# Layer-2 router without GpSimd, and expert-layer ends, norms and logits by halves of the batches

## What was changed

The router of layer 2 drops the operations for kept secondary experts (`keep`, `kept_w`, GpSimd's `weights_that_stay`). The diagonal of the similarity is 0.5 in place of 1, and the expert's own place counts as a candidate of the lowest rank, so one search settles both cases. The logits are read from PSUM without a copy, except in layer 3. VectorE multiplies the stored gate and up, in `weigh`. GpSimd makes the low weights of `early` chunks and then waits for the router's weights. Layer 1 now does 2 chunks ahead, layer 2 does 5 (4 of them before the weights). Last chunks do both halves of `gu` before any `down`. Layer results are copied by ScalarE as each half is done; norms, transposes, logits, layer 2's projections and layer 3's first scores follow by halves. The diff, cut to its core:

```diff
-FFN1 = Ffn("l1", "n4", 8, 2, 8)
-FFN2 = Ffn("l2", "n6", 32, 8, 24, ahead=4)
-FFN3 = Ffn("l3", "n8", 32, 2, 4, gated=False, ahead=3)
+FFN1 = Ffn("l1", "n4", 8, 2, 8, ahead=2, early=2)
+FFN2 = Ffn("l2", "n6", 32, 8, 24, ahead=5, early=4)
+FFN3 = Ffn("l3", "n8", 32, 2, 4, gated=False, ahead=3, early=3)
...
+TURN_AT = {"n5": (5, 7, 1, 3), "n7": (4, 5, 6, 7)}
...
+        def halves_of(f, c, k, part):
 
             a, z = ((0, f.cols), (f.cols, f.cols + D))[part]
-            if part and isinstance(c, int) and c < f.ahead:
-                return kept[c]
-            return both[k][:, a:z]
+            hi, lo = whi[k], wlo[k]
+            if isinstance(c, int) and c < f.early:
+                if f is FFN1:
+                    if part:
+                        hi, lo = wide[0]
+                        a, z = D * c, D * c + D
+                elif c >= 2:
+                    hi, lo = wide[c - 2]
+                elif part:
+                    hi, lo = thin[c]
+                    a, z = 0, D
+            return hi[:, a:z], lo[:, a:z]
...
-                step(1, 1)
-                for c in range(f.ahead):
-                    if f.gated:
-                        gated_products(f, c)
-                    if c + 2 <= min(f.ahead, f.C - 1):
-                        step(c + 2, c % 2)
-                    if f is FFN2 and c == 1:
-                        weights_that_stay()
+                for c in range(1, f.early):
+                    step(c, c % 2)
+                if f.early:
+                    pool.wait_ge(sem("r_wrep"), n + 1)
+                for c in range(max(f.early, 1), min(f.ahead + 1, f.C)):
+                    step(c, c % 2)
                 f.loop(pool, step, f.ahead + 1)
-
-            def gated_products(f, c):
-
-                for hf in range(2):
-                    wait_register("ffn_silu", 2 * f.base + 2 * c + (hf + 1))
-                    t = stored[f.index][2 * c + hf]
-                    pool.tensor_tensor(t, t, sg[hf][:, :], ALU.mult).then_inc(sem("ffn_stored"), 1)
-
-            def weights_that_stay():
-
-                pool.wait_ge(sem("l2r_kept"), 1)
-                sec = oh.rearrange("q (b k e) -> q b k e", b=B, k=8)[:, :, 4:8, :]
-                t = stay.rearrange("q (b j e) -> q b j e", b=B, j=4)
-                kept = rsel.rearrange("q (b e) -> q b e", b=B)
-                ch.link(pool.tensor_tensor(t, sec, kept_w.unsqueeze(3).broadcast_to([Q, B, 4, 32]), ALU.mult))
-                ch.link(pool.tensor_tensor(t[:, :, 0:2, :], t[:, :, 0:2, :], t[:, :, 2:4, :], ALU.add))
-                ch.link(pool.tensor_tensor(kept, t[:, :, 0, :], t[:, :, 1, :], ALU.add))
-                pool.tensor_tensor(kept, kept, rw.rearrange("q (b e) -> q b e", b=B), ALU.add).then_inc(sem("l2r_stay"), 1)
...
+            pool.wait_ge(sem("xnT"), xnT_count("n7") - 2)
+            for b in range(2):
+                stage_queries("l3a", xnT, b, b)
             pool.wait_ge(sem("xnT"), xnT_count("n7"))
-
-            with pool.Fori(0, B // 2) as i:
+            with pool.Fori(1, B // 2) as i:
...
+                for c in range(f.early):
                     store(f, c)
                     if r == "l2r" and c == 0:
                         act.wait_ge(sem("l2r_secT"), 1)
                         for j in range(2):
                             act.activation(secT[:, j * HT:(j + 1) * HT], ps[:, 5 + j, 0:HT], ACT.Copy).then_inc(sem("l2r_secT_sb"), 1)
+                if f.ahead:
+                    for c in range(f.early, min(f.ahead + 1, f.C)):
+                        next_weights(f, c)
...
+            def next_weights(f, c):
                 for part in range(2):
-                    weights_high(f, (1, 16), 1, part)
+                    weights_high(f, (c, 16 * (c // 2 + 1)), c % 2, part)
+
+            def early_weights(f):
+                for c in range(1, f.early):
+                    next_weights(f, c)
 
             def store(f, c):
 
                 for hf in range(2):
                     act.wait_ge(sem(f.name + "_gu_done"), 2 * c + hf + 1)
-                    t = stored[f.index][2 * c + hf]
+                    n = 2 * c + hf
                     if f.gated:
-                        act.activation(t, ps[:, 2 * hf + 1, 0:HT], ACT.Copy)
-                        if c:
-                            act.wait_ge(sem("ffn_stored"), 2 * c + hf - 1)
-                        act.activation(sg[hf][:, :], ps[:, 2 * hf, 0:HT], ACT.Silu).then_inc(sem("ffn_silu"), 1)
+                        act.activation(stored[f.index][2 * n + 1], ps[:, 2 * hf + 1, 0:HT], ACT.Copy)
+                        act.activation(stored[f.index][2 * n], ps[:, 2 * hf, 0:HT], ACT.Silu).then_inc(sem("ffn_silu"), 1)
                     else:
-                        act.activation(t, ps[:, 2 * hf, 0:HT], ACT.Copy).then_inc(sem("ffn_silu"), 1)
-                if c + 2 <= min(f.ahead, f.C - 1):
-                    for part in range(2):
-                        weights_high(f, (c + 2, 16 * (c // 2 + 2)), c % 2, part)
+                        act.activation(stored[f.index][n], ps[:, 2 * hf, 0:HT], ACT.Copy).then_inc(sem("ffn_silu"), 1)
...
-                for m in range(DM):
-                    act.wait_ge(sem(f.name + "_down_done"), 2 * f.C)
-                    act.activation(yT[:, m, 0:HT], ps[:, 4 + 2 * m, 0:HT], ACT.Copy).then_inc(sem("ffn_yT"), 1)
+                for hf in range(2):
+                    act.wait_ge(sem(f.name + "_down_done"), 2 * f.C - 1 + hf)
+                    for m in range(DM):
+                        act.activation(yT[:, m, hf * HT:(hf + 1) * HT], ps[:, 4 + 2 * m + hf, 0:HT], ACT.Copy)\
+                            .then_inc(sem("ffn_yT"), 1)
...
             def router(name, r, f, n):
-                pe.wait_ge(sem("xnT"), xnT_count(name))
                 for b in range(B):
+                    if b % 4 == 0:
+                        transposes(name, b // 4)
+                        pe.wait_ge(sem("xnT"), xnT_count(name) - 2 + b // 2)
                     for m in range(DM):
                         last = mm(ps[0:Q, 4, b * f.E:(b + 1) * f.E], xnT[:, m, b * Q:(b + 1) * Q], gate[n][:, m, :], m == 0, m == DM - 1)
...
+                    if isinstance(c, int) and c == f.C - 1:
+                        gu(c, k, 1)
+                        for hf in range(2):
+                            down(c - 1, 1 - k, hf, c == 1)
+                        return
...
+                def both(c):
                     gu(c, c % 2, 0)
                     if r == "l2r" and c == 1:
                         similar()
                     gu(c, c % 2, 1)
+
+                if not f.ahead:
+                    step(0, 0)
+                for c in range(f.early):
+                    both(c)
                 weight_rows(r)
-                if f.ahead:
-                    for hf in range(2):
-                        gu(f.ahead, f.ahead % 2, hf)
+                for c in range(f.early, f.ahead):
+                    both(c)
+                if f.early == f.ahead and f.ahead:
+                    both(f.ahead)
...
+                    if c == 0 and f.early < f.ahead:
+                        both(f.ahead)
...
+            for hf in range(2):
+                transposes("n5", hf)
+                pe.wait_ge(sem("xnT"), xnT_count("n5") - 2 + 2 * hf)
+                for w in range(2):
+                    for e in range(DM):
                         for m in range(DM):
                             last = mm(ps[:, 4 * w + 2 * e + hf, 0:HT], wqkv[:, w, m, e * 128:e * 128 + 128],
                                       xnT[:, m, hf * HT:(hf + 1) * HT], m == 0, m == DM - 1)
-                last.then_inc(sem("l2_proj"), 1)
+                    last.then_inc(sem("l2_proj"), 1)
...
+            transposes("n7", 0)
+            single("l3a", False, lambda: transposes("n7", 1))
...
-                link(dve.tensor_copy(rl[:, 0:B * E], ps[0:Q, 4, 0:B * E]))
-                link(dve.tensor_reduce(rmx, v3(rl), AX.X, ALU.max))
-                dve.tensor_tensor(v3(rp), v3(rl), bc(rmx.unsqueeze(2), [Q, B, E]), ALU.subtract).then_inc(sem("r_shift"), 1)
+                logits = ps[0:Q, 4, 0:B * E].rearrange("q (b e) -> q b e", b=B)
+                if r == "l3r":
+                    add(dve.tensor_copy(rl[:, 0:B * E], ps[0:Q, 4, 0:B * E]))
+                link(dve.tensor_reduce(rmx, logits, AX.X, ALU.max))
+                dve.tensor_tensor(v3(rp), logits, bc(rmx.unsqueeze(2), [Q, B, E]), ALU.subtract).then_inc(sem("r_shift"), 1)
...
-                    add(dve.tensor_scalar(rank_of, iota[:, 0:4], -1.0, 4.0, ALU.mult, ALU.add))
+                    add(dve.tensor_scalar(rank_of, iota[:, 0:4], -2.0, 8.0, ALU.mult, ALU.add))
...
-                    add(dve.tensor_scalar(far_of, rank, 0.0, FAR, ALU.is_equal, ALU.mult))
+                    link(dve.tensor_tensor(v4(ranked), o[:, :, 4:8, :], by_expert(v3(rank)), ALU.add))
+                    add(dve.tensor_scalar(far_of, ranked, 0.0, FAR, ALU.is_equal, ALU.mult))
...
```

(143 more changed lines are left out.)

6 lines of the change are left out of this document (removed).

## What the kernel has to compute

```python
x = x + _L2_xattn_ref(_layernorm(x, axis=-1), ...)
x = x + _L2_ffn_ref(_layernorm(x, axis=-1), ...)
...
router_logits = x @ gate_weight.T
router_probs = jax.nn.softmax(router_logits.astype(jnp.float32), axis=-1).astype(router_logits.dtype)
router_top_value, router_indices = jax.lax.top_k(router_probs, K)
routing_weights = router_top_value / jnp.clip(jnp.sum(router_top_value, axis=-1, keepdims=True), 1e-12, None)
sim = similarity.astype(jnp.float32)
sim = sim.at[jnp.arange(E), jnp.arange(E)].set(1.0)
prim = router_indices[:, :Ssel]
sec = router_indices[:, Ssel:]
sim_cand = sim[sec[:, :, None], prim[:, None, :]]
best_sim = jnp.max(sim_cand, axis=-1)
best_i = jnp.argmax(sim_cand, axis=-1)
prim_rep = jnp.broadcast_to(prim[:, None, :], sim_cand.shape)
best_primary = jnp.take_along_axis(prim_rep, best_i[..., None], axis=-1)[..., 0]
new_sec = jnp.where(best_sim < THRESHOLD, sec, best_primary) if THRESHOLD > 0.0 else best_primary
...
def expert_step(y, params):
    wgu, wd, cw = params
    gu = x @ wgu.T
    g, u = jnp.split(gu, 2, axis=-1)
    h = jax.nn.silu(g) * u
    y = y + h @ wd.T * cw[:, None]
    return (y, None)
```

## The kernel as it stood

| | us |
|---|---|
| median of 3 runs | 1161.68 (1157.91 to 1161.9) |
| profiled execution, own time | 1153.92 |
| its span | 1152.2 |
| TensorE (PE) busy in the span | 1007.6 (87%) |
| VectorE (DVE) busy | 804.5 (70%) |
| ScalarE (ACT) busy | 520.7 (45%) |
| GpSimd (POOL) busy | 304.7 (26%) |

### Its profile

One profiled execution on the slowest core, in us unless ns is written; L12 is line 12 of the kernel. 1 busy time (PEld: TensorE's weight loads), 2 busy tenths in 40 slices (PEclk: granted clock), 3 DMA queues, 4 the chain that ended last, 5 costly groups with the idle time before them and its releaser, 6 DMA issues.

```text
span 1152.2 us, 25777 instructions
## 1 busy us (share of the span) xinstructions
PE 1007.6 (87%) x8924; PEld 806.4 (70%) x8924; DVE 804.5 (70%) x1453; ACT 520.7 (45%) x1202; POOL 304.7 (26%) x460
## 2 busy tenths in 40 slices
PE   0498999996998999999988979998689999699986
PEld 0287999996566667776778855666679999456575
DVE  6997787887877788888835554443956555587744
ACT  1046656662466677777744312322434444233332
POOL 1124333332322343233333210003713233101030
PEclk9998999998599999999979989997989999899979
DMA  9656677761288699888511706981101215087400
GB/s 311 214 178 161 195 225 213 197 194 41 39 156 157 140 179 189 166 166 178 100 43 45 222 31 228 328 280 31 42 15 55 68 55 188 21 308 280 152 19 28
DMA packets 54867, 168.16 MB, mean 146 GB/s; under 512 B 10849, under 2 KB 29567, under 8 KB 49695
## 3 DMA queue, kind: packets, MB, share of 16 engines
q1 hardware_dynamic: 54816, 167.50, 53.3%
HBM read 145.77 MB, written 21.71 MB: 145 GB/s over the span
## 4 chain that ended last, share of the span: by engine, by line
PE 73%; DVE 15%; issue 4%; POOL 4%; ACT 2%; DMA 1%; SPq 0%; DVEq 0%; POOLq 0%; ACTq 0%
PE ps L1003 69%; POOL sb_wlo L571 3%; DVE sb_mx L1736 2%; PE ps L1334 2%; DVE sb_hlo L1617 1%; DMA sb_arena<-in_ctxP 1%; DVE sb_sg L1594 1%; DVE sb_stat L1382 1%; DVE sb_xnT L1435 1%; ACT sb_sg L833 1%; DVE sb_x L1666 1%; PE ps L1048 1%; PE ps L1170 1%; DVE sb_arena L1568 1%; POOL sb_rstd L559 0%
## 5 line engine op out<-in xcount | busy, mean ns | idle before, releaser
L1736 DVE TENSOR_REDUCE sb_mx<-ps 100x1 f32<-100x482 f32 x384 | 228.4, 652 | 41.3 <-PE ps L1003 34.5
L571 POOL TENSOR_TENSOR sb_wlo<-sb_wraw,sb_whi 128x512 fp32r<-128x512 f32 (+1 forms) x115 | 132.2, 1152 | 267.2 <-DVE sb_hlo L1617 189.2
L1003 PE MATMUL ps<-sb_arena 128*100 128x256 f32 (+10 forms) x660 | 188.7, 434 | 6.2 <-DVE sb_arena L1784 3.7
L1003 PE MATMUL ps<-sb_xhi,sb_whi 128*128 128x400 f32 x472 | 171.6, 364 | 8.2 <-DVE sb_hb L1601 3.0
L1003 PE MATMUL ps<-sb_xlo,sb_whi 128*128 128x400 f32 x472 | 168.3, 357 | 0.0
L1003 PE MATMUL ps<-sb_xhi,sb_wlo 128*128 128x400 f32 x472 | 167.4, 355 | 0.0
L1003 PEld LDWEIGHTS ps<-sb_arena 128*100 128x100 f32 (+4 forms) x660 | 106.8, 170 | 79.4 <-issue 52.4
L1003 PE MATMUL ps<-sb_tail,sb_arena 97*128 97x100 bf16 (+3 forms) x2304 | 135.3, 225 | 3.9 <-issue 3.8
L1003 PEld LDWEIGHTS ps<-sb_tail,sb_arena 97*128 97x128 bf16 (+3 forms) x2304 | 106.3, 101 | 39.7 <-issue 24.6
L1594 DVE TENSOR_TENSOR sb_sg<-sb_sg,sb_Wb 128x400 f32<-128x400 f32 x100 | 65.0, 650 | 98.7 <-ACT sb_sg L833 95.5
L833 ACT ACTIVATE sb_sg<-ps 128x400 f32<-128x400 f32 x102 | 51.6, 505 | 159.4 <-PE ps L1003 159.4
(11 more groups left out here) (224 smaller groups left out, 1694.5 us busy)
## 6 DMA issues: line engine op xcount, KB each, us to landing
sb_arena<-in_ctxB SPq DMA_DIRECT2D x16, 1536.0 KB, 10.7
sb_arena<-in_ctxT SPq DMA_DIRECT2D x16, 1444.0 KB, 10.0
sb_wraw<-in_l_w SPq DMA_DIRECT2D x49, 384.0 KB, 3.1
sb_arena<-parts SPq DMA_DIRECT2D x32, 541.5 KB, 6.1
parts<-sb_arena SPq DMA_DIRECT2D x52, 270.8 KB, 3.9
sb_arena<-in_ctxP SPq DMA_DIRECT2D x18, 722.0 KB, 13.2
sb_arena<-in_ctxA SPq DMA_DIRECT2D x24, 512.0 KB, 8.7
sb_arena<-parts SPq DMA_DIRECT2D x32, 361.0 KB, 7.3
```

The lines of the kernel that those rows point to most:

```text
L571: pool.tensor_tensor(halves_of(f, c, k, part, down_lo, wlo), wraw[k][:, a:z], halves_of(f, c, k, part, down_hi, whi), ALU.subtract).then_i ...
L1003: return pe.matmul(o, l, r, start=start, stop=stop, **kw)
L1736: dve.tensor_reduce(mx[:, h % GRP, j:j + 1], ps[0:Q, j, 0:AW], AX.X, ALU.max).then_inc(sem("l1_amax"), 1)
```

## Measured

Change in run time: -0.77%.

The changed kernel takes 1151.61 us (median of 4 runs, 1150.2 to 1152.05) against 1160.62 for the kernel before on the same chip: ratio 0.9923, 95% interval 0.9902 to 0.9945. It is 9 us faster, where the forecast was 27, and lies 3.6 us above the range. The profiled execution took 1151.98.

The account below looks back on a forecast made before the run. TensorE bounds the kernel inside the expert layers but waits where the change acts; gains of 9 + 1 + 6 + 3 + 1 + 6 + 1, about 27 us, take 1161.7 to 1135, range 1122 to 1148.

Parts of the forecast that it names:

- Layer 2: Router of layer 2: operations removed or faster and logits earlier gain about 11, products moved to VectorE cost some 2: 9 us.
- a stall: Layer 2, after the router's weights: a stall there goes, which may add 1 or 2 us; counted as 1.
- The operation on lead: Router chain of layer 2: this operation, 6.02 us on 32 elements a partition beside GpSimd, is taken out, gaining 6.
- the comparison that makes `tied`: Router chain of layer 2: with GpSimd idle it falls from 2.94 us to about 1.24, gaining 1.7.
- logits by halves: Router of layer 2: logits done half by half start VectorE's chain about 2.7 us earlier.
- Ends of layers 0, 1 and 2 and starts of layers 1 and 3 (and the last output): Work by halves moves into idle time: ends 3, 6 and 1 us, starts 3 each, last output 1.
- Start of layer 1: Start of layer 1: a gain of 3 us, as at the start of layer 3.
- End of layer 2 to the attention of layer 3: End of layer 2: about 1 us gained, as VectorE waits for all of n7 ahead of its masks.
- End of layer 1: End of layer 1: half of the 12.86 us first projection fits into idle time; 6 gained with the reordered last chunk.
- End of layer 0: End of layer 0, before the queries: the same step by halves as at layer 1's end gains 3 us.
- Start of layer 3 and last output: The start of layer 3 gains 3 us and the last output 1.
- The strongest way to a slower kernel: VectorE's doubled stored-chunk work and later low halves starve TensorE, clock low at layer starts: about 1170 us; slower 0.03.

## Looking back

### Why the prediction was wrong

The kernel became faster, as forecast, but by 9 us instead of 27. The main cause: the gain comes from layer 2 alone, and the halves gave back elsewhere what they gained, because the second half's transposes were queued behind the first half's logits or scores on TensorE. This accounts for 10 to 11 of the 18 us that are missing. Two runs show it. The kernel before with nothing but the new router arithmetic took 1151.8 us against 1159.46, as fast as the whole change (1151.61; ratios to the kernel before 0.9939 and 0.9923). The whole change with both halves' transposes put ahead of the logits and scores took 1140.6, that is 11 us less by the medians and 10 by the ratios. In that order too some 8 of the forecast 27 us are missing, at the ends of layers 0 and 1 and the starts of layers 1 and 3, and no run shows what took them.

- Layer 2, forecast 9, and 1 for a stall: the size was right. From the last norm to the last `down` it takes 181.80 us instead of 191.75, 10 less. The operation on lead (6.02) and the copy of the logits are gone, the comparison that makes `tied` (the forecast called it a product) takes 1.24 instead of 2.94, and TensorE's wait for the weights fell from 12.8 to 2.8. That the sum fits is in part luck, as its terms missed both ways: the search for the 8 largest begins 3.9 us later after the norm instead of 3.1 earlier, VectorE needs 22.2 us from there to the weights instead of 34.6, which is 12.4 less where some 8 were forecast, and the way from the weights to the last `down` is 1.4 shorter instead of 1 longer. The Trainium skill, "SBUF — State Buffer", section "Who interferes with whom", says that a VectorE instruction with two inputs in SBUF contends with a GpSimd instruction that reads SBUF. The traces agree: that comparison takes 2.94 us in the kernel before and 1.69 with the new router arithmetic alone, where GpSimd works beside it, and 1.24 in the changed kernel, where GpSimd waits.
- One term of it failed: logits by halves were to start that chain 2.7 earlier. It does start 7.5 us after the norm's last factor instead of 9.7, but then the search for the 8 largest waits 7.07 us for the exponential, which stands on ScalarE behind the weights of chunk 3, not loaded until 814 us, and begins 15.4 us after that factor instead of 11.5. With that exponential put ahead of these weights the stretch was only 3.25 us shorter in the trace, as VectorE took 2.9 us longer beside GpSimd again (a cast of 64 elements 1.27 instead of 0.20).
- Ends of layers 0, 1 and 2 and starts of layers 1 and 3 (and the last output), forecast 17 together: this is the step that failed. With the reordered last chunk, and with the start of layer 0, they lost 1.9 in the trace (+2.03 - 0.98 - 0.26 + 2.95 - 2.87 + 3.51 - 2.51). The forecast took each split for work that moves into idle time, from idle times of one engine; it did not follow the order of the queues.
- Start of layer 1, forecast a gain of 3 without a sum: a loss of 2.95. The second half was normed at 598.48 us and transposed only at 600.24, behind the first half's logits, themselves held by a copy that ScalarE does behind the first weights. The Trainium skill, "TensorE: Matmul & The Clock Gate", section "The mechanism", says that matmuls start and end strictly in program order. The trace agrees: ready 1.8 us before, those transposes start when the 16 logit matmuls end. With both halves' transposes first 2.45 of the loss is gone, but no gain appears. The start of layer 0, for which nothing was forecast, lost 2.03 in the same way, and gets 3.05 back with the transposes first.
- End of layer 2 to the attention of layer 3, forecast a gain of 1: a loss of 3.51. The forecast had seen that VectorE's masks wait for all of the transposed tokens, but not that their second half would stand behind 6.81 us of scores, nor that those scores would start 3.39 us late behind GpSimd's copies of the queries. With transposes first these 3.51 turn into a gain of 2.84, of which the later attention takes back 1.47.
- End of layer 1, forecast 6: 2.87, and 1.4 in a second execution with the same code there (34.13 us instead of 35.55). The first projection starts earlier after the last `down`, but the second half's transposes come after it, 3.9 us after their input is complete. No run undid this one, so this reading rests on the trace.
- End of layer 0, forecast 3: 0.26. The first batch is normed at 281.53, 1.7 earlier than before, but VectorE norms the second half (from 288.24, for 1.38) before it takes the first maxima. This too was read from the trace alone.
- Start of layer 3 and last output, forecast 4: 2.51, not separated.
- The strongest way to a slower kernel, TensorE starved by VectorE's products of stored chunks, did not come: TensorE waits for them at most 0.3 us each, 1.4 in all.

### What to carry to other kernels

When a stage is split into halves, write down each engine's queue in order and look at what now stands ahead of the second half's first instruction: 0.85 us of transposes behind 6.81 us of scores cost several us on the engines that wait for them. Put the short instructions that let other engines start ahead of the first half's bulk. Idle time in a profile tells what a split could win, only the order of the queues tells whether it does; and a variant with one part of the change alone shows whether the other parts pay.

### What was not expected of the hardware

The attention of layer 1 takes a different time from execution to execution: 295.04 us in the profiled one of the kernel before, 300.17 with the new router arithmetic alone, whose code there is the same, and 296.97 to 300.21 in the others. The difference between the first two lies in the first three batches, and most of it is not idle time: those took 106.14 us with TensorE busy for 97.77, and 111.25 with it busy for 101.96, at a mean granted clock of 0.87 and 0.84. With the new arithmetic alone the clock fell to the lower of its two levels (1.2 GHz instead of 2.4) after three pauses of TensorE for which the trace shows no wait (`issue`, 3.21, 2.03 and 2.63 us); in the kernel before it did so after one (2.09), and not after another (2.02). In the changed kernel these batches took 111.40, of which 2.2 more than before are busy and 3.1 idle. What TensorE waits for in those pauses stays open. So the profiled execution of before (1153.92) lay below all three times on its page (1157.91 to 1161.9), and a difference of one stage between two traces has to be taken from the stages that the change touches.
